# The seventh block of y joins the maximum that sets y's scale

## The edit

`SEEN_Y` goes from 6 to 7. `y_max` gets a fifth part, block 6, so `own_maxima` now waits for seven blocks. The bound remains for block 7 alone: the maxima of W, B and the half-finished sums cover one block instead of two, one W reduction (`w_max(6)`) is gone, and the operation that took the larger of two W maxima has one operand less. The wait of TensorE for the half-sums' maximum moves from block 6 to block 7.

```diff
-SEEN_Y = 6
+SEEN_Y = 7
...
-    assert OC == SEEN_Y + 2
+    assert OC == SEEN_Y + 1
...
-    Y_PARTS = [(0, 2), (2, 4), (4, 5), (5, 6)]
+    Y_PARTS = [(0, 2), (2, 4), (4, 5), (5, 6), (6, 7)]
...
             def w_maxima():
                 dve.wait_ge(s_wmax, OC - SEEN_Y)
-                step(V.tensor_scalar(mx[:, 0, MX_W:MX_W + 1], w_part[:, 0:1], w_part[:, 1:2], float(K - head * P),
-                                     ALU.max, ALU.mult))
+                step(V.tensor_scalar(mx[:, 0, MX_W:MX_W + 1], w_part[:], float(K - head * P), None, ALU.mult))
...
             b_max()
-            w_max(6)
             w_low(EARLY + 7)
             y_max(0)
             y_max(1)
             w_max(7)
             w_maxima()
             y_max(2)
             y_max(3)
+            y_max(4)
             own_maxima()
             y_scale()
```

## The program it belongs to

```python
# per core: x is (256, 1024) f32
base  = einsum('btd,od->bto', x, W)                       # W 1024 x 1024, f32
h     = einsum('btd,erd->bter', x, A)                     # 8 experts, rank 16
y     = base + 2.0 * einsum('bter,bte,eor->bto', h, gates, B)   # gates: top 2 of 8, softmax
gate  = y @ W_gate.T ; up = y @ W_up.T                    # 3584 x 1024, f16
out   = x + (silu(gate) * up) @ W_down.T                  # 1024 x 3584, f16
```

## Baseline

| what | value |
|---|---|
| time, median of 3 | 191.49 us (190.66 to 191.68) |
| profiled execution, own time | 190.97 us |
| profiled execution, span of the slowest core (core 4) | 189.0 us |
| spans of the 8 cores | 186.6 to 189.0 us |
| granted TensorE clock, mean of each core | 0.998 to 1.000 |
| TensorE busy | 182.6 us (97%) |
| VectorE busy | 102.9 us (54%) |
| ScalarE busy | 62.0 us (33%) |
| GpSimd busy | 2.8 us (1%) |

### Its profile

How to read it: one execution, slowest core, us unless ns; L and a number is a source line. 1 busy time by engine, 2 the same in 40 slices (tenths; PEclk the granted TensorE clock), 3 DMA queues, 4 the chain that set the end, 5 groups by cost and what they waited for, 6 DMA issues and landing times.

```text
span 189.0 us, 2578 instructions; the slowest of 8 cores (186.6 to 189.0 us)
## 1 busy us (share of the span) xinstructions
PE 182.6 (97%) x942; PEld 97.9 (52%) x942; DVE 102.9 (54%) x236; ACT 62.0 (33%) x133; POOL 2.8 (1%) x19
## 2 busy tenths in 40 slices
PE   7699999999999999999999999999999999999993
PEld 2288999964444444444444444444444344444442
DVE  0157999873664553654544545577775931343123
ACT  3157733065433334243333343466544000000000
POOL 0010100000000000000000000000000000000000
PEclk9999999999999999999999999999999999999999
DMA  4999999813787896987794630000000010000000
GB/s 56 214 331 298 297 358 336 297 48 103 313 292 232 311 324 176 341 306 299 232 375 153 204 126 0 0 2 0 3 0 0 0 55 31 28 21 7 28 28 29
DMA packets 9628, 29.55 MB, mean 156 GB/s; under 512 B 1296, under 2 KB 3344, under 8 KB 9616
## 3 DMA queue, kind: packets, MB, share of 16 engines
q1 hardware_dynamic: 9616, 29.40, 46.8%
HBM read 28.34 MB, written 1.05 MB: 155 GB/s over the span
## 4 chain that ended last, share of the span: by engine, by line
PE 76%; issue 14%; DMA 4%; DVE 3%; ACT 1%; SPq 0%; POOLq 0%; POOL 0%; DVEq 0%
PE banks L326 40%; PE banks L350 20%; PE banks L290 4%; DMA w_raw<-W 4%; PE banks L292 4%; PE banks L293 4%; PE banks L261 2%; DVE h L572 1%; PE banks L347 1%; PE banks L310 1%; PE banks L311 1%; PE banks L312 1%; ACT h L719 0%; DVE hf L551 0%; DVE o_sb L598 0%
## 5 line engine op out<-in xcount | busy, mean ns | idle before, releaser
L326 PE MATMUL banks<-y,gu_ring 128*128 128x512 f16 x448 | 97.0, 379 | 0.0
L326 PEld LDWEIGHTS banks<-y,gu_ring 128*128 128x128 f16 x448 | 43.7, 98 | 52.9 <-DVE y L530 1.6
L350 PE MATMUL banks<-h,wd 128*128 128x512 f16 x218 | 47.4, 379 | 0.1
L350 PEld LDWEIGHTS banks<-h,wd 128*128 128x128 f16 x218 | 21.2, 98 | 26.2 <-DVE h L572 0.9
L544 DVE TENSOR_TENSOR up_sum<-banks,low_sums 128x256 f32<-128x256 f32 x28 | 11.9, 424 | 33.1 <-ACT low_sums L707 33.1
L713 ACT ACTIVATE sg<-gate_sum,y_sc 128x256 f32<-128x256 f32 x28 | 14.2, 509 | 21.6 <-DVE gate_sum L538 21.6
L700 ACT COPY low_sums<-banks 128x256 f32<-128x256 f32 x28 | 10.3, 369 | 27.1 <-PE banks L326 27.1
L290 PE MATMUL banks<-xs,w_hi 128*128 128x256 f32 x62 | 18.0, 290 | 0.2
L292 PE MATMUL banks<-xs,w_hi 128*128 128x256 f32 x62 | 17.5, 283 | 0.0
L293 PE MATMUL banks<-xs,w_lo 128*128 128x256 f32 x62 | 17.5, 282 | 0.0
L582 DVE SCALAR_TENSOR_TENSOR o_sb<-banks,h_sc,x_raw 128x256 f32<-128x256 f32 x8 | 3.9, 483 | 21.6 <-PE banks L350 21.6
(11 more groups left out here) (84 smaller groups left out, 81.9 us busy)
## 6 DMA issues: line engine op xcount, KB each, us to landing
gu_ring<-Wgu SPq DMA_DIRECT2D x28, 512.0 KB, 5.5
wd<-Wd SPq DMA_DIRECT2D x8, 896.0 KB, 7.4
w_raw<-W SPq DMA_DIRECT2D x8, 384.0 KB, 11.8
outT<-o_sb SPq DMA_DIRECT2D x8, 128.0 KB, 1.9
x_raw<-xT SPq DMA_DIRECT2D x1, 768.0 KB, 9.7
w_raw<-W SPq DMA_DIRECT2D x4, 128.0 KB, 7.5
w_raw<-W SPq DMA_DIRECT2D x2, 256.0 KB, 8.2
a_raw<-AT SPq DMA_DIRECT2D x2, 256.0 KB, 9.4
```

The source lines that it names most:

```text
L326: mm = MM(banks[:, gu_bank(m, s), :], w[:, s, k, :], y[:, k].rearrange("p a t -> p (a t)"), start=(k == 0), stop=(k == KC - 1), skip_group ...
L350: mm = MM(bank, wd[:, o, m, :], h[:, m].rearrange("p a t -> p (a t)"), start=(m == ms[0]), stop=(m == ms[-1]))
```

## Expected

TensorE was taken as the bound, busy 182.6 of 189.0 us. Collecting the maxima 1.25 us later, less about 0.2 us of slack, would lose 1.05 to 1.25 us: 192.65 us, range 192.0 to 193.4.

## On the chip

New time over old: 1.0066, so slower.

| what | before | after |
|---|---|---|
| time, median of 14 runs each | 191.61 us | 193.13 us |
| ratio after/before | | 1.0066 (95% interval 1.0039 to 1.0093) |
| profiled execution, own time | 190.97 us | 193.35 us |
| span of its slowest core | 189.0 us (core 4) | 191.2 us (core 6) |
| TensorE busy, slowest core | 182.6 us | 183.5 us |

The kernel got slower by 0.66%, which is 1.26 us of 191.61, with an interval of 0.75 to 1.78 us. The ratio compares only the fast runs (10 of the 14 before and 12 of the 14 after; each of the others took over 215 us), so it is not the quotient of the two medians.

A forecast was written before the change was run, and what follows sets the result against it.

The forecast's parts named there:

- never stops: Around the change, from block 6 through block 7 to the first chunk at 40.34, TensorE was said to run without stopping.
- the lower end of the range, 192.0 us: If y's splitting catches up with TensorE and half the idle time refills later, 0.5 us remain: about 192.0 us.
- VectorE's saving is worth nothing: One W reduction of 0.94 us leaves VectorE ahead of the scale, but block 6's end at 37.95 doesn't move.
- the new reduction starts 0.05 us after block 6's end: Block 6's y reduction starts about 38.0, takes 0.4, then 0.14 us gap: collection at about 38.55, 1.25 us later.
- about 0.2 us before TensorE wants it: Before the change, y's first low part was reckoned ready at 40.15, about 0.2 us before TensorE's first chunk.
- TensorE idles about 1.05 us: First low part comes at about 41.4 after the change, so TensorE idles about 1.05 us ahead of the first chunk.
- had less slack: Later low parts of y come 0.41 us apart but had less slack, so 1.05 to 1.25 us are lost.
- The time of 192.65 us: Whole kernel after the change: 192.65 us, range 192.0 to 193.4; chance of slower by over 0.5% 0.63.
- a clock that drops over the new idle time would add to it: On the slow side, a clock drop over the new idle time ahead of the first chunk adds time; no size given.

## Afterwards

### Why the prediction came true, and which term in it was off

**The main cause.** The kernel is slower by 1.26 us (ratio 1.0066, 1.0039 to 1.0093) because the common scale of y now needs block 6, and VectorE waits for TensorE to finish it. The collection of the maxima starts 1.27 us later relative to TensorE's last matmul of block 7, and TensorE stands idle for 1.15 us ahead of the first gate and up chunk, on all eight cores. With the reduction of block 6 left out and everything else of the change kept, the kernel took 191.87 us, ratio to the kernel before 0.9997 (0.996 to 1.0034). With that reduction kept but reading block 5, which is long finished, it was 0.9987 (0.9955 to 1.0018). Neither had idle time there.

**That TensorE is the bound and "never stops" here, so that a later scale costs time: right in what it was used for.** From the first chunk's first matmul to the last group of the down product it took 144.19 us before and after, and nothing of the loss came back; the lower end of the range, 192.0 us, rested on half of it coming back. But TensorE did stop a little before the change: for 0.03 us ahead of the first chunk and for 0.16 us inside it, where its fifth matmul waited for the third low part of y. Both are gone when the reduction of block 6 is left out.

**That VectorE's saving is worth nothing, since the end of block 6 doesn't move with it: right.** The dropped W reduction and the smaller ones brought VectorE forward by 1.07 us when nothing made it wait. That gave back those 0.03 and 0.16 us in the trace, too little for the timed runs to show. In the changed kernel they only made VectorE wait longer, 2.09 us, for block 6.

**That the new reduction starts 0.05 us after block 6's end and takes 0.4 us, that 0.14 us pass before the collection, and that this is 1.25 us later than before: right.** Measured on core 4: 0.04 us (36.52 to 36.56), 0.42 us, 0.14 us, 1.27 us later.

**That the first low part is there "about 0.2 us before TensorE wants it", so that "TensorE idles about 1.05 us" and 1.05 to 1.25 us are lost: this is the step that was off.** The prediction took the 0.2 us between the end of VectorE's first low part (40.15) and TensorE's first matmul of the chunk (40.34) for time to spare. 0.04 us of them are a misreading: it took half of the 0.88 us listed for the first two low parts, whose spans overlap, but the first alone takes 0.48 us and ends at 40.19. The other 0.15 us is the time that the hand-over takes. From the start of VectorE's first split to the start of TensorE's first matmul of the chunk it is 0.63 us in the kernel before (39.71 to 40.34), 0.63 us after (39.56 to 40.19), and 0.63 us again with block 7's maximum taken in too (43.08 to 43.71); over all eight cores of these three kernels it is 0.62 to 0.64 us. Between these kernels the collection of the maxima moved from 2.91 us ahead of TensorE's last matmul of block 7 to 1.64 us ahead of it and to 0.88 us behind it, and the chunk's start followed each time: one starts the other. Where TensorE really was late, with the reduction of block 6 left out, it was 1.65 to 1.85 us. And when the kernel before was given one more reduction of 0.33 us, TensorE's start moved by 0.33 us. So the chain had no slack at all, the whole 1.27 us arrives, and the loss is at or just over the upper end of what was reckoned. The Trainium skill, "Perfetto Trace Analysis", section "DVE / Act Engine Instruction (TENSOR_ADD, Activation, etc)", puts the spreading of the semaphore after the end that the profile reports. The trace has a gap there, of 0.15 us behind the first low part and of 0.06 us behind the third; if the spreading takes equally long both times, it is at most 0.06 us, and what the rest of the 0.15 us is stays open.

**That the later low parts "had less slack", so that up to 1.25 us are lost: not so.** The third one was late already before the change, by 0.16 us, and it was late by the same after it. With the first low part late, all the others are late with it, and they add nothing: from the chunk's first matmul on the two kernels run alike.

**The time of 192.65 us: held.** By the ratio it is 191.49 x 1.0066 = 192.75 us, and the median in the comparison, 193.13 us, lies in the range of 192.0 to 193.4 as well.

**That "a clock that drops over the new idle time would add to it": it did not drop here.** After the change the granted clock stays at 1.00 (2.4 GHz) in the stretches around the idle 1.15 us, on all eight cores. With block 7's maximum taken in too, TensorE idled 3.66 us, the clock fell to 0.50 (1.2 GHz) behind it, and on core 1 another 1.52 us were lost. The Trainium skill, "TensorE: Matmul & The Clock Gate", section "What's actually happening", says that the clock gate grants only these two levels. On that core the stretch of 2 us that is wholly behind the fall shows 0.50, and the one two stretches on shows 1.00; the 0.69 between them fits a mean over a stretch in which it rose, so the trace agrees.

### What to carry to other kernels

Before adding an input to a reduction that everything waits for, ask when that input is finished by the engine that makes it, not how much work the reducing engine saves: here a tighter bound and 0.8 us less of VectorE's work cost 1.26 us, because the new input was the second last to be made. A gap between a producer's end and a consumer's start is not slack until it has been seen to shrink. That it is alike from core to core proves nothing: with the reduction of block 6 left out it was alike within 0.02 us on five of the cores, and yet it was more than a microsecond of real slack. The test is to shift the producer against the consumer's own work: where the gap stays as it is, it is a hand-over, and any delay goes through whole. And an end is read from a row of one instruction, since a row of several gives a span in which neighbours overlap. The bound on the late blocks is what lets the scale's chain run beside TensorE. How many blocks it must cover is read from the length of the chain from the end of the awaited block to the chunk's first matmul (here 3.67 us: 0.60 us to the collection of the maxima and 3.07 us from there) against the matmul time behind that block (2.52 us for each block here). With one block behind it 1.15 us are idle, with none 3.67 us. Two (5.04 us) cover the chain, but only if VectorE gets to the collection in time: before the change it was busy with other maxima and began the collection 1.85 us after the end of block 5, which used up all the room that was left.

### What the runs showed of the hardware that was not expected

- The hand-over from VectorE's write of y to the matmul that reads it took 0.15 us beyond the reported end for the chunk's first matmul and 0.06 us for its fifth, on all eight cores before and after the change; that from TensorE's modelled end to VectorE's reduction took 0.04 us.
- An idle time of 1.15 us between long busy stretches left the granted clock at 1.00. One of 3.66 us was followed by a low clock on all eight cores (0.50 to 0.56 in the lowest stretch of 2 us), and their mean clock was 0.990 or 0.991. The first chunks behind it took 1.2 to 1.7 us longer, depending on the core. At the start of core 6 after the change the clock fell to 0.50 as well, after TensorE had been idle for 1.80 us of one stretch of 2 us and for 0.53 us of the next.
- Reductions of one block of 128x256 from PSUM take 0.42 us one by one, but two in a row took 0.76 us on every core before the change and three 1.09 us, since the spans of neighbours overlap in the trace. It is not always so: after the change two took up to 0.86 us.
